# Reordering the first two blocks and moving the last group's statistics in an 8-core attention and feed-forward kernel

### What is the reference?

```python
def reference(x, w_qkv, b_qkv, w_out, b_out, omega, quad_nodes, quad_weights,
              rail_maker, rail_up_proj, w_cproj):
    x = x + layernorm(attn(layernorm(x)))
    x = x + layernorm(ffn(layernorm(x)))       # eps 1e-5, no gain, no shift
    return x

def attn(x):                                   # 16 heads of 64
    q, k, v = split(x @ w_qkv.T + b_qkv)
    qf, kf = features(q), features(k)          # 2 x 32 features a head
    ctx = cumulative_over_tokens(qf, kf, v) / max(qf . cumsum(kf), 1e-6)
    return ctx @ w_out.T + b_out

def features(z):                               # r = 0, 1
    p = (z / max(|z|, 1e-12)) @ omega[r]
    return p**2 / sqrt(32) * exp(clip(p * sqrt(2 s_r) - s_r, -20, 20)) / sqrt(32) * sqrt(w_r)

def ffn(x):                                    # 64 rails of 16, 4 heads, hidden 16384
    h = gelu(rail_up_proj @ (rail_maker @ x))
    return h @ w_cproj.T
```

### What was edited?

Blocks 0 and 1 are written out by hand on TensorE, VectorE and ScalarE: K of block 0, K of block 1, then V of both blocks for the first half of its columns, then for the second half; V's weights come in two transfers, one for each half, and the state of block 0 is added after that. The first LayerNorm stands ahead of the work on the small constants, a first Ln on ScalarE stands ahead of all else there, and the upper part of the bias row is cast by ScalarE instead of being transferred a second time. In the last group VectorE adds the partial product and forms the row sum in one instruction; ScalarE then squares the row less its mean with a running sum, takes Ln and Exp, and scales; the last tile is scaled, added and stored in two halves. Further waits and counts follow from this order.

```diff
@@ -49,8 +49,16 @@
+    if b == 0:
+
+        return ([("TX", 0, 0), ("TX", 0, 1)] + [("K", 0, i) for i in range(4)]
+                + [("TX", 1, 0), ("TX", 1, 1)] + [("K", 1, i) for i in range(4)]
+                + [("V", 0, 0), ("V", 0, 1), ("V", 1, 0), ("V", 1, 1), ("V", 0, 2), ("V", 0, 3)]
+                + [("TX", 2, 0), ("V", 1, 2), ("TX", 2, 1), ("V", 1, 3)])
+    if b == 1:
+        return []
...
+def v_count(b, j):
+
+    if b < 2:
+        return 4 * (j // 2) + 2 * b + j % 2 + 1
+    return 4 * b + j + 1
...
@@ -371,11 +385,13 @@
             def proj_v(b, j, part):
-                tt, oh = j // 2, j % 2
+                oh, tt = j // 2, j % 2
                 if part == 0:
-                    p_bank(("V", b, j), "a_v", 4 * b + j + 1)
+                    p_bank(("V", b, j), "a_v", v_count(b, j))
+                    if b == 0 and tt == 0:
+                        t.wait_ge(S["dwv%d" % oh], 16)
                     if b == 0 and j == 0:
-                        t.wait_ge(S["dwv"], 16)
+                        t.wait_ge(S["a_hi"], 1)
                         t.wait_ge(S["dlo"], 16)
                 ps = psP[P_BANK["V", b, j]]
                 for db in range(4 * part, 4 * part + 4):
...
@@ -545,14 +561,61 @@
             t.wait_ge(S["deye"], 16)
             tx(0, 0)
             tx(0, 1)
-            for b in range(NC):
+            for i in range(3):
+                proj_k(0, i, 0)
+                proj_k(0, i, 1)
+            proj_k(0, 3, 0)
+            t.wait_ge(S["dcst"], 16 * 2)
+            norm_k(0, 0, (0,))
+            proj_k(0, 3, 1)
+            om_k(0, 0)
+            tx(1, 0)
+            om_k(0, 1)
+            tx(1, 1)
+            proj_k(1, 0, 0)
+            norm_k(0, 1, (1,))
+            proj_k(1, 0, 1)
+            om_k(0, 2)
+            proj_k(1, 1, 0)
+            proj_k(1, 1, 1)
+            om_k(0, 3)
+            proj_k(1, 2, 0)
+            proj_k(1, 2, 1)
+            proj_k(1, 3, 0)
+            norm_k(1, 0, (0,))
+            proj_k(1, 3, 1)
+            proj_v(0, 0, 0)
+            om_k(1, 0)
+            proj_v(0, 0, 1)
+            om_k(1, 1)
+            proj_v(0, 1, 0)
+            proj_v(0, 1, 1)
+            norm_k(1, 1, (1,))
+            proj_v(1, 0, 0)
+            proj_v(1, 0, 1)
+            om_k(1, 2)
+            proj_v(1, 1, 0)
+            proj_v(1, 1, 1)
+            om_k(1, 3)
+            proj_v(0, 2, 0)
+            proj_v(0, 2, 1)
+            proj_v(0, 3, 0)
+            proj_v(0, 3, 1)
+            tx(2, 0)
+            proj_v(1, 2, 0)
+            proj_v(1, 2, 1)
+            tx(2, 1)
+            proj_v(1, 3, 0)
+            proj_v(1, 3, 1)
+            state(0, 0)
+            state(0, 1)
+            key_sums(0, 0, (0, 1))
+            for b in range(2, NC):
                 a = b - 1
                 for i in range(3):
                     proj_k(b, i, 0)
                     proj_k(b, i, 1)
                 proj_k(b, 3, 0)
-                if b == 0:
-                    t.wait_ge(S["dcst"], 16 * 2)
                 norm_k(b, 0, (0,))
...
-                if b:
-                    state(a, 0)
-                    state(a, 1)
-                    key_sums(a, 0, (0, 1))
+                state(a, 0)
+                state(a, 1)
+                key_sums(a, 0, (0, 1))
...
@@ -952,14 +1014,20 @@
+            v.memset(small_f[:, 0:12], 1.0)
             v.memset(cst_b[:, 0:1], EPS)
-            v.memset(S_sb[:, :], 0.0)
-            for vv in va:
-                v.memset(AP(vv, 64, [[2 * 1056, 128], [66, 32], [1, 1]]), 1.0)
             v.memset(cst_b[:, 2:3], LN_NS_HALF)
             v.memset(ones2[:, :], 1.0)
             v.memset(onec[:, :], 1.0)
-            v.memset(kc_run[:, :], 0.0)
+            v.memset(kc_run[:, :], 0.0).then_inc(S["v_ini"], 1)
+            ln1_stats(0, 0)
+            ln1_stats(0, 1)
+            ln1_apply(0, 0)
+            ln1_apply(0, 1)
+            tx(0, 0)
+            tx(0, 1)
+            ln1_stats(1, 0)
+            ln1_stats(1, 1)
             v.wait_ge(S["din"], 16 * 3)
             v.tensor_scalar(small_f[:, 0:3], qnw_sb[:, 0:3], 0.0, None, op0=ALU.max)
...
             v.tensor_scalar(svecs[:, 3:6], qnw_sb[:, 0:3], -1.0, None, op0=ALU.mult)
             v.tensor_scalar(small_f[:, 6:9], qnw_sb[:, 3:6], 0.0, 1e-18, op0=ALU.max,
                             op1=ALU.max).then_inc(S["v_sv"], 1)
-            ln1_stats(0, 0)
-            ln1_stats(0, 1)
-            ln1_apply(0, 0)
-            ln1_apply(0, 1)
-            tx(0, 0)
-            tx(0, 1)
+            v.wait_ge(S["dbf"], 16)
+            v.wait_ge(S["a_hi"], 1)
+            v.tensor_tensor(bvo_lo[:, :], bvo_f[:, :], biasrows[0:1, :],
+                            op=ALU.subtract).then_inc(S["v_lo"], 1)
+            ln1_apply(1, 0)
+            ln1_apply(1, 1)
             v.wait_ge(S["a_sv"], 1)
             v.tensor_scalar(svecs[:, 6:9], small_f[:, 0:3], INV_SQRT32, None, op0=ALU.mult)
             v.drain()
             v.tensor_scalar(svecs[:, 9:12], svecs[:, 6:9], cscale_sb[:, 0:1], None,
                             op0=ALU.mult).then_inc(S["v_cst"], 1)
-            v.wait_ge(S["dbr"], 16)
-            v.wait_ge(S["dbf"], 16)
-            v.tensor_tensor(bvo_lo[:, :], bvo_f[:, :], biasrows[0:1, :],
-                            op=ALU.subtract).then_inc(S["v_lo"], 1)
-
-            for b in range(NC):
+            norm_k(0, 0, (0,))
+            zn_k(0, 0)
+            tx(1, 0)
+            zn_k(0, 1)
+            tx(1, 1)
+            for vv in va:
+                v.memset(AP(vv, 64, [[2 * 1056, 128], [66, 32], [1, 1]]), 1.0)
+            v.memset(S_sb[:, :], 0.0)
+            norm_k(0, 1, (1,))
+            feat_k(0, 0)
+            zn_k(0, 2)
+            zn_k(0, 3)
+            norm_k(1, 0, (0,))
+            feat_k(0, 1)
+            zn_k(1, 0)
+            zn_k(1, 1)
+            ln1_stats(2, 0)
+            ln1_stats(2, 1)
+            norm_k(1, 1, (1,))
+            ln1_apply(2, 0)
+            ln1_apply(2, 1)
+            feat_k(1, 0)
+            zn_k(1, 2)
+            zn_k(1, 3)
+            tx(2, 0)
+            tx(2, 1)
+            feat_k(1, 1)
+            key_sums(0, 0, 1)
+            for b in range(2, NC):
                 a = b - 1
                 ln1_stats(b + 1, 0)
                 ln1_stats(b + 1, 1)
@@ -1001,8 +1092,7 @@
                 zn_k(b, 2)
                 zn_k(b, 3)
                 tx(b + 1, 1)
-                if b:
-                    key_sums(a, 0, b)
+                key_sums(a, 0, b)
                 feat_k(b, 1)
             for b in range(NC, NB):
                 a, z = b - 1, b - 2
...
@@ -1115,27 +1205,41 @@
-            def add_x1(tile):
...
             def last_bias(tile):
 
                 r = tile % 4
                 v.wait_ge(S["a_rf"], tile + 1)
-                v.tensor_tensor(tmf[:, r:r + 1], mvf[:, 2 * r:2 * r + 1], rsf[:, 4 + r:5 + r], op=ALU.mult)
-                v.drain()
-                v.scalar_tensor_tensor(rsf[:, 8 + r:9 + r], tmf[:, r:r + 1], -1.0, cm2[:, tile:tile + 1],
-                                       op0=ALU.mult, op1=ALU.subtract).then_inc(S["v_nmf"], 1)
+                v.scalar_tensor_tensor(rsf[:, 8 + r:9 + r], smf[:, 4 + r:5 + r], rsf[:, 4 + r:5 + r],
+                                       cm2[:, tile:tile + 1], op0=ALU.mult,
+                                       op1=ALU.subtract).then_inc(S["v_nmf"], 1)
...
                 part = psB[:, (T % 2) * 1024:(T % 2) * 1024 + 1024]
+                if grp == NG - 1:
+
+                    r = tile % 4
+                    if tile >= 1:
+                        last_bias(tile - 1)
+                    v.wait_ge(S["p_cp"], T + 1)
+                    v.scalar_tensor_tensor(acc, acc, 1.0, part, op0=ALU.mult, op1=ALU.add,
+                                           accum_out=smf[:, r:r + 1]).then_inc(S["v_oa"], 1)
+                    v.drain()
+                    v.tensor_scalar(smf[:, 4 + r:5 + r], smf[:, r:r + 1], -1.0 / DM, None,
+                                    op0=ALU.mult).then_inc(S["v_sm"], 1)
+                    if tile >= 1:
+                        add_x1(tile - 1, 0, 1024)
+                    continue
                 v.wait_ge(S["p_cp"], T + 1)
                 if grp == 0:
                     if T == 0:
@@ -1157,17 +1261,9 @@
                         out_resid(k + 1)
                     elif T % 4 == 3:
                         out_stats(k + 1)
-                if grp == NG - 1:
-                    r = tile % 4
-                    v.drain()
-                    stats(mvf[:, 2 * r:2 * r + 2], acc, 0).then_inc(S["v_sf"], 1)
-                    if tile >= 1:
-                        last_bias(tile - 1)
-                    if tile >= 2:
-                        add_x1(tile - 2)
             last_bias(NT - 1)
-            add_x1(NT - 2)
-            add_x1(NT - 1)
+            add_x1(NT - 1, 0, 512)
+            add_x1(NT - 1, 512, 1024)
 
...
             def evict_v(b, j):
```

(109 more changed lines are left out.)

### What does the profiler show before the change?

How to read it: one execution, slowest core, us unless ns; L and a number is a source line. 1 busy time by engine, 2 the same in 40 slices (tenths; PEclk the granted TensorE clock), 3 DMA queues, 4 the chain that set the end, 5 groups by cost and what they waited for, 6 DMA issues and landing times.

```text
span 1563.1 us, 26755 instructions; the slowest of 8 cores (1554.5 to 1563.1 us)
## 1 busy us (share of the span) xinstructions
PE 1465.1 (94%) x9864; PEld 743.4 (48%) x9864; DVE 764.3 (49%) x1194; ACT 686.3 (44%) x1069; POOL 53.1 (3%) x87
## 2 busy tenths in 40 slices
PE   3899989999999959899999999999999999999995
PEld 2566665566666534343444444444444444444442
DVE  3466536777777765732333333333333333333388
ACT  2577776777677634522222222222222222222275
POOL 2000000000000001100000000000000000000000
PEclk9899999999999979999999999999999999999998
DMA  9911101322321654417033033033033033033046
GB/s 169 188 58 56 55 28 42 109 89 76 96 99 64 122 166 147 162 55 108 1 54 55 1 54 55 1 55 55 0 55 55 1 55 54 1 55 54 1 145 232
DMA packets 45166, 114.24 MB, mean 73 GB/s; under 512 B 3921, under 2 KB 6097, under 8 KB 45009
## 3 DMA queue, kind: packets, MB, share of 16 engines
q0 software_dynamic: 30176, 69.51, 22.0%
q1 hardware_dynamic: 14866, 43.02, 8.2%
HBM read 129.59 MB, written 26.21 MB: 100 GB/s over the span
## 4 chain that ended last, share of the span: by engine, by line
PE 81%; DMA 4%; DVEq 4%; ACT 3%; DVE 3%; issue 3%; ACTq 1%; POOL 0%; POOLq 0%
PE psB L757 51%; PE psP L342 10%; PE psP L382 7%; PE psP L521 3%; PE psZ L731 2%; DMA wv_bf<-wqkvT 2%; DVEq L1162 2%; PE psPt L314 2%; PE psP L386 1%; PE psF L408 1%; DMA wc<-wcT 1%; DMA xt<-x_own 1%; DVE st L785 1%; DVEq L787 1%; PE psS L459 1%
## 5 line engine op out<-in xcount | busy, mean ns | idle before, releaser
L757 PE MATMUL psB<-wc,h 128*128 128x512 bf16 x4096 | 912.7, 380 | 7.7 <-DVE oacc L1146 3.9
L757 PEld LDWEIGHTS psB<-wc,h 128*128 128x128 bf16 x4096 | 390.0, 98 | 492.6 <-issue 45.7
L1146 DVE TENSOR_TENSOR oacc<-oacc,psB 128x1024 f32<-128x1024 f32 x240 | 293.0, 1221 | 540.5 <-PE psB L757 540.5
L1318 ACT ACTIVATE h<-psZ 128x1024 bf16<-128x1024 f32 x128 | 131.1, 1024 | 621.4 <-PE psZ L731 621.2
L382 PE MATMUL psP<-wv_bf,xT 128*128 128x512 bf16 x512 | 134.2, 387 | 10.4 <-DMA wv_bf<-wqkvT 10.4
L1319 ACT ACTIVATE h<-psZ 128x1024 bf16<-128x1024 f32 x128 | 130.2, 1017 | 0.0
L342 PE MATMUL psP<-xT,wk_bf 128*128 128x256 bf16 x1024 | 126.5, 276 | 2.1 <-DVE xT L806 2.0
L342 PEld LDWEIGHTS psP<-xT,wk_bf 128*128 128x128 bf16 x1024 | 98.4, 99 | 18.4 <-issue 6.3
L1188 ACT ACTIVATE zK<-psP,bqkv_sb 128x256 bf16<-128x256 f32 x128 | 53.4, 471 | 39.9 <-PE psP L342 39.7
L521 PE MATMUL psP<-wout_bf,ctxT 128*128 128x512 bf16 x256 | 65.6, 380 | 4.9 <-ACT zQ L1188 3.8
L382 PEld LDWEIGHTS psP<-wv_bf,xT 128*128 128x128 bf16 x512 | 44.8, 99 | 49.3 <-issue 16.7
(11 more groups left out here) (136 smaller groups left out, 1115.3 us busy)
## 6 DMA issues: line engine op xcount, KB each, us to landing
wc<-wcT POOLq DMA_DIRECT2D x16, 2048.0 KB, 15.4
xl<-x_carry SPq DMA_DIRECT2D x16, 512.0 KB, 5.0
xl<-x_own SPq DMA_DIRECT2D x16, 512.0 KB, 4.2
ao_dr<-ao SPq DMA_DIRECT2D x32, 256.0 KB, 2.0
ai<-ao_dr POOLq DMA_DIRECT2D x16, 512.0 KB, 5.7
xt<-x_own POOLq DMA_DIRECT2D x16, 512.0 KB, 5.3
x_dr<-xt POOLq DMA_DIRECT2D x16, 512.0 KB, 3.3
y_out<-oacc SPq DMA_DIRECT2D x16, 512.0 KB, 2.9
```

The lines of the kernel that those rows point to most:

```text
L757: m = t.matmul(psB[:, c:c + 512], hb[st % 3][:, cc * 512 + tt * 128:cc * 512 + tt * 128 + 128], wcb[grp % 2][:, cc * 1024 + oh * 512:cc * ...
L1146: v.tensor_tensor(acc, acc, part, op=ALU.add).then_inc(S["v_oa"], 1)
L1318: a.activation(hb[st % 3][:, b * 2048:b * 2048 + 1024], psZ[:, 0:1024], AF.Gelu)
```

### What were the times without the change?

| what | before |
|---|---|
| time, median of 3 runs | 1561.55 us (1561.17 to 1585.83) |
| the profiled execution: its own time, and its span | 1565.07 us, 1563.1 us |
| busy share of the span: PE, DVE, ACT | 94%, 49%, 44% |
| 30 to 40 us: busy PE, DVE, ACT; granted clock | 2.18, 3.27, 3.90 us; 0.73 |
| 40 to 50 us: the same | 7.45, 2.83, 0.59 us; 0.59 |
| 80 to 120 us: the same | 40.00, 25.28, 28.83 us; 1.00 |
| 1500 to 1520 us: the same | 19.42, 18.90, 18.46 us; 1.00 |
| 1530 to 1540 us: the same | 8.75, 9.49, 8.85 us; 1.00 |

### What was expected?

The start and the last group set the sum, with TensorE busy nearly all the time between: 1561.55 - 11 (start) + 11 (last group), rounded to 1561 us, range 1551 to 1571; chance 0.95 within 2%.

### Did it help?

Run time went up by 0.53%.

The change makes the kernel slightly slower: 1570.85 us (median of 6 runs, 1568.7 to 1573.22) against 1563.38 us, a ratio of 1.0053 with a 95% interval of 1.0037 to 1.0069, which is about 8.3 us (5.8 to 10.8 us). The ratios leave disturbed executions out, so they are not quite the quotients of the medians. The profiled execution took 1571.37 us, its span is 1569.8 us (core 4).

The account below looks back on a forecast made before the run.

Parts of the forecast that it names:

- The step on the last group: Last column group: ScalarE's added squares make two tiles take 11 to 11.7 us; net loss 11 us (7 to 15).
- the term for the start: First two blocks: filling TensorE's wait for V's weights and LayerNorm first gain 11 us (8 to 14), 15 at best.
- The forecast's own counter-case: Block 1's chain fills the gap badly: start gains 3 us, tail loses 15, about 1574 us; over 2% slower: chance 0.03.
- LayerNorm first: Start of the kernel: putting LayerNorm first gives about 2 us.
- The gap behind V's weights: TensorE's 10.36 us wait after block 0's K: block 1's transposes and K (about 8 us) go in, removing the wait.
- Some 3 us of slow matmuls: Start, after the wait for V's weights: four V matmuls take 1.86 us, later four 1.03; some 3 us would go.

### Why the forecast of no change was wrong

The forecast set 11 us gained in the first two blocks against 11 us lost in the last group of columns, and put the time at 1561 us. Measured were 1570.85 us against 1563.38 us before, a ratio of 1.0053 (1.0037 to 1.0069): slower, and at the very edge of the range that was given, 1551 to 1571 us. **The main cause of the outcome is the square that the last group gives to ScalarE for each tile.** With the last group changed alone the kernel was 9.4 us slower than before (1573.46 against 1564.53 us); with the same change but squares of 64 instead of 1024 columns it was 2.3 us faster than before. The forecast had this loss in its sum. What it lacked is the other side: the new first two blocks were to pay for it, and gave 1.7 us.

The step on the last group held: ScalarE's work for two tiles was to pass the 8.62 us that VectorE needed for them, and to set the pace at 11 to 11.7 us. Two tiles took 10.9 to 11.24 us, 11.0 us on the mean. The net loss was to be 11 us (7 to 15); alone it measured 9.4 us. The sum behind it came out right in part by luck. It put ScalarE's work before at 8.3 us, but the trace before gives 7.9 us (two GELUs of 1.02 us, two table loads of 1.28, two scalings of 1.23 and four short instructions of 0.20), with ScalarE waiting 0.86 us and more for VectorE's statistics within most pairs of tiles; and it left out the reading of the squares' sums, 0.19 us each. The two errors nearly cancel: with two squares of 1.15 us the trace after gives 10.6 us, the forecast had 10.8 us.

VectorE did become less busy, 5.4 of 10 us in 1530 to 1540 us against 9.49 before, but the work went to an engine that was busy for 8.85 of 10 us already. Moving VectorE's addition ahead of the wait for the previous tile's root left two tiles at 10.66 us, hardly more than ScalarE's 10.6 us of work, and the kernel no faster, so in the main the load sets the pace, not the order. Part of that load, before as after, are two table loads for every two tiles, 1.28 us each, since GELU and the logarithm alternate. The Trainium skill, ScalarE: Activation LUTs, section "Table sets: the hidden batching unit", gives as a rule to batch activations by set; this trace agrees that each change of set brings a load (11 loads in the last group, 14.1 us), and no run here tried another order of them.

The step that failed is the term for the start, "so I keep 11 us (8 to 14)": with the first two blocks changed alone the kernel was 1.7 us faster than before (0.2 to 3.4 us; 1562.81 against 1563.95 us). The forecast's own counter-case, block 1's chain filling the gap badly and the start gaining only 3 us, came close to this. Three parts of the term went wrong.

- LayerNorm first was given 2 us. The transposes did start at 9.97 us instead of 19.31 us on core 4 (10.8 instead of 17.0 us on the mean of the cores), but TensorE then waited 3.77 and 3.18 us for the two halves of K's weights. The first norms of K, which stand near the end of block 0's K, began at 29.9 us on the mean of the cores, before at 29.2 us. Nothing was gained: the wait changed its name from LayerNorm to K's weights. This is read from the traces alone; no run changed when K's weights arrive.
- The gap behind V's weights was taken as filled. The forecast named block 1's chain of input, LayerNorm and transposes as a risk, but allowed only 4 us for it (15 to 11 us) without following the lists of VectorE and ScalarE. On VectorE the copy of block 1's transposes stood behind a product that waited for the inverse norms: 3.95 us of TensorE idle. On ScalarE finished V tiles stood behind a LayerNorm root that waited 4.49 us for VectorE: 1.58 us of TensorE idle. With these two places moved, and nothing else, the state of block 0 began at 63.6 us (69.8 with the lists as changed, 73.0 before), and the kernel with the last group of before was 5.6 us faster than before (1558.66 against 1563.95 us) instead of 1.7 us. So a state 9.4 us ahead of before, near the forecast, was to be had from the same idea, though only 5.6 us of it reached the kernel's time.
- Some 3 us of slow matmuls were taken as gone. They were exchanged for others: on core 4, after the waits for K's weights, 24 matmuls took 5.28 us where eight elsewhere take 1.03 us, and the granted clock was 0.70 in 20 to 30 us and 0.84 in 30 to 40 us, means between TensorE's levels of 1.2 and 2.4 GHz. On every core it was between 0.66 and 0.84 in one of these two stretches.

The two measured parts add up: 9.4 us lost and 1.7 us gained make 7.7 us, against the 8.3 us that the ratio gives. Of the 9.3 us that the start fell short, the order of the two places accounts for 3.9 us by a run; the rest is read from the traces and was not tested.

One thing stays open. With the two places moved, the state of block 0 came 9.4 us earlier than before, the first multiplication for Q 9.5 us earlier (198.2 against 207.7 us), but the first of the feed-forward stage only 6.8 us earlier (573.5 against 580.3 us, means of the cores). Some 2.7 us are given back in the blocks of the core's own tokens; which wait takes them was not tried.

### What carries over to other kernels?

Before moving work off the engine that sets the pace, add up the receiving engine's work over the same period, table loads included: if it is already near full, the pace passes to it, and what the first engine saves is lost. Where programs are fixed lists, a filled gap is worth only what the other engines' lists allow: for each item ask which later item, ready by then, stands behind it. When a first wait is taken away, look for the wait that ends just behind it before giving its time to the sum.

### What did the runs show of the hardware?

A change of ScalarE's table cost 1.3 us in all here: the Exp ended at 1538.39 us, the load ran from 1538.41 to 1539.69 us, and GELU began at 1539.70 us. The Trainium skill, ScalarE: Activation LUTs, section "What ACT_TABLE_LOAD costs", gives 1283 ns for the load and about 1380 ns of drain, 2.66 us for each switch; the load agrees (1283 ns), a drain of that length does not show in this trace, and the measurement decides. A running sum added little on both engines: reading it out took 0.08 us on VectorE, beside an addition of 1.21 us that was as long as without it (1.22 us), and 0.19 us on ScalarE, beside a square of 1.15 us.
